# Paired turns in the projection ring, visits every six columns, and lone units on four array quarters, in a pairwise-interaction kernel

### Which function is being tuned?

```python
e = jnp.stack([tbl_f[ids[:, f]] for f in range(32)], axis=1)
pw = jnp.einsum('bpi,pij->bpj', e[:, ids_x, :], w)
z = jnp.einsum('bpj,bpj->bp', pw, e[:, ids_y, :])
h = jnp.concatenate([z, dense_ctx], axis=1)
h = jnp.maximum(h @ W_top1 + b_top1, 0.0)
h = jnp.maximum(h @ W_top2 + b_top2, 0.0)
y = h @ W_top3
```

### What does the change do?

Twins of tiles 1 to 3 are turned two at a time, right before a visit to the sums, into a slot of the ring of projections, and VectorE copies the slot into `vT` with one instruction; in the first tile they are still turned one by one, but into the ring and copied by VectorE as well. The visits come after every six column units and take the quads whose columns are at least three units old; the ring of products has ten slots instead of eight. Items of the tower stand in the middle of a stretch of six. A lone unit's four matmuls use the four 64x64 quarters of the array (two row halves by two column halves) one after the other, where before two of them shared the pair of quarters off the diagonal with the next two. The bank of the transposes (`desk_ps`) is left to the tower and the turning of the crossed sums.

```diff
-VISIT = 4
+VISIT = 6
...
-GROUP_RING, PROJ_RING, PROD_RING, CROSS_RING = 3, 3, 8, 2
+GROUP_RING, PROJ_RING, PROD_RING, CROSS_RING = 3, 3, 10, 2
 SUM_LAG = 3
-LEAD = 6
+LEAD = 5
+TOWER_VISITS = [0, 1, 2, 3, 4, 6, 8, 10]
...
+    ends = [column(n) for n in range(VISIT - 1, TILES * COLUMNS, VISIT)]
+    mids = [column(n) for n in range(VISIT // 2 - 1, TILES * COLUMNS, VISIT)]
+    turns = {}
     for t in range(1, TILES):
-        limit = None
-        for k in range(TWINS - 1, -1, -1):
-            m = TWINS - 1 - k
+        limit = ends[-1]
+        for k in range(TWINS - 2, -1, -2):
             first = min(u for u, x in enumerate(UNITS[t]) if turned_for(x) > k)
...
+            turns[spot] = ("T", t, (k, k + 1))
             limit = spot
...
+    towers = {}
+    for t in range(1, TILES):
+        spots = [s for s in mids if s[0] == t and s[1] > 1]
+        for n, v in enumerate(TOWER_VISITS):
+            towers[spots[v]] = ("M", t - 1, n - 1) if n else ("F", t - 1, 0)
...
+            n = nth(t, u)
+            if n % 2:
+                quads.append((t, n % COLUMNS // 2, place(t, u)))
+            if (t, u) in towers:
+                out.append(towers[t, u])
             if n % VISIT < VISIT - 1:
                 continue
...
+            if (t, u) in turns:
+                out.append(turns[t, u])
+            while quads and quads[0][2] + PROJ_RING <= place(t, u):
+                add_quad(out, *quads.pop(0)[:2])
...
-            def turned(t, k):
-                m = TWINS - 1 - k
-                act.wait_ge(s_turn, t * TWINS + k + 1)
-                if t:
-                    act.wait_ge(s_prod, last_use(t - 1, m) + 1)
-                act.activation(vT[:, m, 0:width(t)], desk_ps[:, 0:width(t)], ACT.Copy).then_inc(s_vt, 1)
...
                 for n in range(2):
-                    b = GROUP * h + 2 * n
-                    act.activation(v_lone[EMBED:P, n, 0:width(t)], vT[EMBED:P, b, 0:width(t)], ACT.Copy)
-                    last = act.activation(v_lone[0:EMBED, n, 0:width(t)], vT[0:EMBED, b + 1, 0:width(t)], ACT.Copy)
+
+                    part = slice((1 - n) * EMBED, (2 - n) * EMBED)
+                    for half in range(2):
+                        last = act.activation(v_lone[half * EMBED:(half + 1) * EMBED, n, 0:width(t)],
+                                              vT[part, GROUP * h + 2 * n + half, 0:width(t)], ACT.Copy)
                 last.then_inc(s_vlone, 1)
...
+            def turned(t, ks):
+
+
+                dve.wait_ge(s_turn, turn_count(t, ks[0]))
+                slot = proj[RING.index(("T", t, ks)) % PROJ_RING]
+                m = TWINS - 1 - ks[-1]
+                dve.tensor_copy(vT[:, m:m + len(ks), 0:width(t)], slot[:, 0:len(ks), 0:width(t)]).then_inc(s_vt, 1)
...
+            def free_slot(n):
+
+                if n >= PROJ_RING:
+                    kind, t, x = RING[n - PROJ_RING]
+                    if kind == "T":
+                        pe.wait_ge(s_vt, turn_count(t, x[0]))
+                    else:
+                        pe.wait_ge(s_prod, UNIT0[t] + x + 1)
+                return proj[n % PROJ_RING]
+
+            def turn(t, ks):
+                into = free_slot(RING.index(("T", t, ks)))
+                for k in ks:
+                    pe.wait_ge(*landed(t, k))
+                    at = (TWINS - 1 - k) % GROUP * P
+                    for blk in range(TILE_BLOCKS[t]):
+                        last = pe.transpose(into[:, ks[-1] - k, blk * P:(blk + 1) * P],
+                                            rows[:, group_turn(t, k) % GROUP_RING, blk, at:at + P], ident[:, :])
                 last.then_inc(s_turn, 1)
...
                 if kind == "lone":
                     for n in range(2):
-                        b = 4 * a + 2 * n
-                        pe.matmul(into[EMBED:P, n, 0:width(t)], lhsT=w_lone_sb[0:EMBED, a, n, :],
-                                  rhs=vT[0:EMBED, b, 0:width(t)], start=True, stop=True)
-                        last = pe.matmul(into[0:EMBED, n, 0:width(t)], lhsT=w_lone_sb[EMBED:P, a, n, :],
-                                         rhs=vT[EMBED:P, b + 1, 0:width(t)], start=True, stop=True)
+                        part = slice(n * EMBED, (n + 1) * EMBED)
+                        for half in range(2):
+                            last = pe.matmul(into[half * EMBED:(half + 1) * EMBED, n, 0:width(t)],
+                                             lhsT=w_lone_sb[part, a, half, :],
+                                             rhs=vT[part, GROUP * a + 2 * n + half, 0:width(t)],
+                                             start=True, stop=True)
                     last.then_inc(s_proj, 1)
                     return
...
-                if kind in "TFM":
-
-                    wait(pe, s_vt, turns)
+                if kind in "FM":
+
                     wait(pe, s_flat, flips)
```

More of the change, by code:

```diff
@@ L48 @@
 QUADS = COLUMNS // 2
-VISIT = 4
-VISITS = COLUMNS // VISIT
+VISIT = 6
 SLOTS = 16
@@ L146, in chunk_pairs @@
         return [(2 * a + n, 2 * m), (2 * a + n, 2 * m + 1)]
-    b = 4 * a + 2 * n
-    return [(2 * b + 2, 2 * b + 3), (2 * b, 2 * b + 1)]
+    return [(2 * b, 2 * b + 1) for b in (GROUP * a + 2 * n, GROUP * a + 2 * n + 1)]
 def z_row(c, half):
@@ L161, in dense_row, with column @@
     return (CROSS_BANK - 1) * P + 32 * (d // 4) + 28 + d % 4
-GROUP_RING, PROJ_RING, PROD_RING, CROSS_RING = 3, 3, 8, 2
+GROUP_RING, PROJ_RING, PROD_RING, CROSS_RING = 3, 3, 10, 2
 SUM_LAG = 3
-LEAD = 6
+LEAD = 5
+TOWER_VISITS = [0, 1, 2, 3, 4, 6, 8, 10]
 def schedule():
-    after = {}
-    mid = [(t, unit_of_column(t, n)) for t in range(TILES) for n in range(1, COLUMNS, VISIT)]
-    end = [(t, unit_of_column(t, n)) for t in range(TILES) for n in range(3, COLUMNS, VISIT)]
     def place(t, u):
         return UNIT0[t] + u
+    def column(n):
+        return n // COLUMNS, unit_of_column(n // COLUMNS, n % COLUMNS)
+    ends = [column(n) for n in range(VISIT - 1, TILES * COLUMNS, VISIT)]
+    mids = [column(n) for n in range(VISIT // 2 - 1, TILES * COLUMNS, VISIT)]
+    turns = {}
     for t in range(1, TILES):
-        limit = None
-        for k in range(TWINS - 1, -1, -1):
-            m = TWINS - 1 - k
+        limit = ends[-1]
+        for k in range(TWINS - 2, -1, -2):
             first = min(u for u, x in enumerate(UNITS[t]) if turned_for(x) > k)
[L186 to L190, removed]
-            limit = spot
[L192 to L200, removed]
+            spot = max(s for s in ends if place(*s) <= place(t, first) - LEAD and s < limit and s not in turns)
+            for m in (TWINS - 1 - k, TWINS - 2 - k):
+                assert place(*spot) >= last_use(t - 1, m), (t, k, spot, last_use(t - 1, m), UNIT0[t])
+            turns[spot] = ("T", t, (k, k + 1))
+            limit = spot
+    towers = {}
[3 more added lines that the diff above has]
+            towers[spots[v]] = ("M", t - 1, n - 1) if n else ("F", t - 1, 0)
+    out, cross, quads, turned = [], [], [], 0
     for t in range(TILES):
@@ L203, in schedule @@
             if t == 0:
-                for k in range(turned, turned_for(x)):
-                    out.append(("T", 0, k))
+                out += [("T", 0, (k,)) for k in range(turned, turned_for(x))]
                 turned = max(turned, turned_for(x))
-            lone = {h for h in range(GROUPS) if ("T", t, TWINS - 1 - GROUP * h) in out and ("L", t, h) not in out
-                    and place(t, u) >= lone_before(t, h) + SUM_LAG or x[:2] == ("lone", h)}
-            out += [("L", t, h) for h in sorted(lone) if ("L", t, h) not in out]
+            for h in range(GROUPS):
+                done = {k for e in out if e[:2] == ("T", t) for k in e[2]}
+                ready = TWINS - 1 - GROUP * h in done and place(t, u) >= lone_before(t, h) + SUM_LAG
+                if ("L", t, h) not in out and (ready or x[:2] == ("lone", h)):
+                    out.append(("L", t, h))
@@ L210, in schedule @@
             out.append(("U", t, u))
-            while waiting and place(*waiting[0]) + SUM_LAG <= place(t, u):
-                out.append(("S", *waiting.pop(0)))
+            while cross and place(*cross[0]) + SUM_LAG <= place(t, u):
+                out.append(("S", *cross.pop(0)))
             if x[0] == "cross":
-                waiting.append((t, u))
+                cross.append((t, u))
                 continue
[L216 to L219, removed]
@@ L220, in schedule @@
-            n = nth(t, u) - t * COLUMNS
+            n = nth(t, u)
[3 more added lines that the diff above has]
+                out.append(towers[t, u])
             if n % VISIT < VISIT - 1:
                 continue
[L223 to L237, removed]
+            if (t, u) in turns:
+                out.append(turns[t, u])
+            while quads and quads[0][2] + PROJ_RING <= place(t, u):
+                add_quad(out, *quads.pop(0)[:2])
@@ L240, with add_quad, turn_count @@
+    out += [("S", *w) for w in cross]
+    for q in quads:
+        add_quad(out, *q[:2])
```

(53 more changed lines are left out.)

### What did one profiled run look like?

How to read it: one execution, slowest core, us unless ns; L and a number is a source line. 1 busy time by engine, 2 the same in 40 slices (tenths; PEclk the granted TensorE clock), 3 DMA queues, 4 the chain that set the end, 5 groups by cost and what they waited for, 6 DMA issues and landing times.

```text
span 862.5 us, 14816 instructions
## 1 busy us (share of the span) xinstructions
PE 796.5 (92%) x4048; PEld 286.6 (33%) x4048; DVE 575.2 (67%) x499; ACT 602.2 (70%) x4281; POOL 484.1 (56%) x518
## 2 busy tenths in 40 slices
PE   0367999899999999999999999999999999999988
PEld 0123333333333333333333333333333333333333
DVE  0133778688885556888875556788885556888850
ACT  0011688899968568888778568897787557898762
POOL 6777777777777777637257777637347770000000
PEclk9998999999999999999999999999999999999999
DMA  8311311111111111101001111101001110000000
GB/s 312 126 26 28 100 27 28 27 27 28 29 26 27 27 30 27 24 14 28 12 18 28 27 29 27 26 11 27 15 15 28 28 29 6 1 1 2 1 0 1
DMA packets 18498, 27.86 MB, mean 32 GB/s; under 512 B 8865, under 2 KB 9137, under 8 KB 17777
## 3 DMA queue, kind: packets, MB, share of 16 engines
q0 software_dynamic: 16384, 16.81, 8.5%
q1 hardware_dynamic: 1312, 8.53, 2.6%
q10 hardware_dynamic: 720, 1.58, 0.5%
HBM read 26.87 MB, written 0.01 MB: 31 GB/s over the span
## 4 chain that ended last, share of the span: by engine, by line
PE 82%; POOL 7%; ACT 6%; issue 3%; DVE 1%; DMA 1%; DVEq 0%; ACTq 0%
PE proj L557 34%; PE z_ps L571 18%; PE proj L560 13%; POOL rows L354 7%; PE desk_ps L591 6%; ACT prod_x L431 5%; PE proj L547 3%; PE desk_ps L531 3%; PE desk_ps L598 3%; PE proj L591 1%; DVE prod L500 1%; DVE prod_x L513 0%; PE proj L598 0%; ACT vT L410 0%; DMA rows<-tbl,ids_sb 0%
## 5 line engine op out<-in xcount | busy, mean ns | idle before, releaser
L354 POOL DMA_INDIRECT rows<-tbl,ids_sb x512 | 483.4, 944 | 229.0 <-issue 153.9
L500 DVE TENSOR_TENSOR prod<-proj,vT 128x1024 f32<-128x1024 f32 x352 | 416.0, 1217 | 174.3 <-PE proj L557 173.8
L431 ACT ACTIVATE prod_x<-prod_x 128x64 f32<-128x64 f32 x2048 | 489.6, 242 | 46.4 <-DVE prod_x L513 32.8
L431 ACT ACTIVATION_READ_ACCUMULATOR prod_x<-prod_x 128x1 f32 x2048 | 385.9, 188 | 0.0
L557 PE MATMUL proj<-vT,w_sb 64*128 64x512 f32 x1408 | 364.4, 625 | 12.9 <-issue 5.8
L513 DVE TENSOR_TENSOR prod_x<-proj,rows 128x1024 f32<-128x1024 f32 x128 | 156.1, 1219 | 73.1 <-PE proj L560 68.4
L557 PEld LDWEIGHTS proj<-vT,w_sb 64*128 64x128 f32 x1408 | 129.1, 190 | 203.0 <-issue 117.0
L571 PE MATMUL z_ps<-prod,sel 128*32 128x512 f32 x1472 | 176.7, 598 | 0.0
L560 PE MATMUL proj<-w_sb,vT 64*128 64x512 f32 x512 | 138.3, 616 | 0.0
L410 ACT ACTIVATE vT<-desk_ps 128x512 f32<-128x512 f32 x64 | 37.7, 589 | 119.7 <-PE desk_ps L531 119.7
L531 PE MATMUL desk_ps<-ident,rows 128*128 128x128 f32 x256 | 44.0, 297 | 44.7 <-DMA rows<-tbl,ids_sb 42.2
(11 more groups left out here) (28 smaller groups left out, 95.3 us busy)
## 6 DMA issues: line engine op xcount, KB each, us to landing
rows<-tbl,ids_sb POOLq DMA_INDIRECT x512, 2.4
w_sb<-w_cols SPq DMA_DIRECT2D x1, 2944.0 KB, 23.7
w_sb<-w_cols SPq DMA_DIRECT2D x1, 1920.0 KB, 16.0
w_sb<-w_cols SPq DMA_DIRECT2D x1, 1408.0 KB, 11.2
w_sb<-w_cols SPq DMA_DIRECT2D x1, 1024.0 KB, 7.5
w_sb<-w ACTq DMA_DIRECT2D x1, 1024.0 KB
w_sb<-w ACTq DMA_DIRECT2D x1, 512.0 KB
w_sb<-w_cols SPq DMA_DIRECT2D x1, 384.0 KB, 3.1
```

Source lines behind the costliest of these rows:

```text
L354: pool.indirect_dma_start(rows[:, turn % GROUP_RING, blk, at:at + EMBED], None, tables[field], bass.IndirectOffsetOnAxis(ap=ids_sb[:, FIRS ...
L431: last = act.activation(x, x, ACT.Copy, accum_out=z_x[:, blk, at + p:at + p + 1])
L500: dve.tensor_tensor(prod[:, n % PROD_RING, :, 0:width(t)], proj[U % PROJ_RING][:, :, 0:width(t)], target, ALU.mult).then_inc(s_prod, 1)
```

### What were the times without the change?

| what | value |
|---|---|
| time, median of 3 runs | 866.72 us (865.59 to 866.72) |
| profiled execution: own time, span | 864.43 us, 862.5 us |
| TensorE (PE) busy | 796.5 us, 92% |
| ScalarE (ACT) busy | 602.2 us, 70% |
| VectorE (DVE) busy | 575.2 us, 67% |
| GpSimd (POOL) busy | 484.1 us, 56% |
| granted TensorE clock, mean | 0.989 of full speed |
| chain of waits that ended last | PE 82%, POOL 7%, ACT 6% |
| TensorE busy from 242 to 445 us and from 445 to 648 us | 201.31 us of 203 in each |
| VectorE busy in the same two stretches | 148.19 us and 148.14 us |
| twin units, TensorE busy (L557) | 364.4 us |
| sums of quads, TensorE busy (L571) | 176.7 us |
| crossed units, TensorE busy (L560) | 138.3 us |
| lone units, TensorE busy (L547 and L549, at the same time) | 31.2 us each |
| turns, TensorE busy (L531); copies of them by ScalarE (L410) | 44.0 us; 37.7 us |

### What was expected?

TensorE was taken to bound the kernel, busy 796.5 of 862.5 us. Terms 14 + 6 + 7 - 2 + 4 - 20 = 9 us, about 11 with ScalarE, gave 855.5 us, 8 times in 10 between 841 and 869.

### What happened to the run time?

Run time went up by 1.8%.

The kernel became slower: 881.86 us (median of four runs, 878.56 to 884.82) against 866.15 us for the kernel before (four runs), a ratio of 1.0184 with a 95% interval of 1.0135 to 1.0233: slower beyond the noise, though the interval does not settle whether by more than 2%. Two of the four executions (878.56 and 879.39 us) had a mean granted clock of 0.984, the other two (884.32 and 884.82 us) 0.973 and 0.977, and the profile is of the first. In the profiled execution the span is 876.2 us instead of 862.5 us.

The account below looks back on a forecast made before the run.

Parts of the forecast that it names:

- 62 switches less: Between units and sums on TensorE: 92 visits become about 61, each switch costs about 0.1 us, saving 6 us.
- case for slower: All runs stall and first-tile turns wait behind VectorE's products: some 20 us more, 876 us; chance of slower 0.20.
- The stall of the ring: Runs of about eight units overfill three slots between TensorE and VectorE: 0.9 us per run, 20 us lost in all.
- The lone units: 16 lone units on TensorE fall from 1.86 to about 0.96 us with four quarters at once, giving back 14.4 us.
- Turns by twos: 24 pairs of turns beside visits, estimated at 1.07 us each, save 0.3 us apiece, 7 us.
- towers: Tower items now break runs of units on TensorE, losing 24 x 0.1 = 2 us.
- waits before the towers: TensorE's waits for turns before tower items go away, gaining some 4 us.
- ScalarE's copies going to VectorE: ScalarE loses 37.7 us of copies between its sums; a little gain, taking the sum from 9 to about 11 us.
- The first tile's turns: In the first tile each single turn waits behind VectorE's products before the next unit; part of some 20 us more.

### Why was the prediction wrong?

The forecast was 11 us faster, and the kernel became 15.7 us slower by the medians.

**The main cause: visits to the sums every six column units.** A visit is a stretch in which TensorE sums products, a few quads at a time, between two runs of units. Putting it right in two steps moved the kernel from a ratio of 1.0184 to the kernel before to 0.9837, 30 us less. About half of that is a wait that the forecast did not have, the other half a stall that it had.

**The step that failed: visits were counted by their number alone.** The forecast took 92 visits becoming 61 as 62 switches less, 6 us, and treated the quads in a visit as free of waits. But the sums of 16 quads share one PSUM bank, which ScalarE copies out when it is full. With two quads to a visit a bank always ended with a visit, and the copy was hidden behind the next run of units. With mostly three, seven visits ran across a bank's end, and TensorE stood there for the whole copy: 2.60 us idle before one such quad, 10.8 us in all. With nothing changed but that a visit stops at a bank's end the kernel took 864.52 us instead of 881.86, 15.8 us less by the ratios (10 to 22); the trace shows 13.3 us of it in the later three tiles, 11.0 in the gaps themselves and 1.6 in a stretch at half the clock behind one of them. In the kernel before there was no wait on this copy, but only because the 16 quads of a bank, and the 14 of a tile's last, are multiples of two. The forecast's own case for slower, 876 us, rested on the ring and on the turns of the first tile; the bank's end was not in it.

**The stall of the ring: right, and near in size.** The forecast said that runs of about eight units, with VectorE at 1.16 us each and TensorE at 0.86, would fill the three slots between the two engines and cost 20 us, against 6 us of switches between kinds of matmul saved: a net loss of 14 us. It counted 36 such runs, seven in each later tile and fifteen in the first, and let the gathers hide a part; the trace has 28 of seven to ten units, seven in every tile, so that the sum for the first tile came near in part by luck. With the visits every four again (and no visit across a bank's end in either kernel) the time fell by 14.2 us (11 to 17; of the two traces' difference, 6 us lie in the later tiles and 7 in the first, where a different clock may hold a part). In the trace of the kernel after, 84 units went at VectorE's pace instead of 13 before, an estimated 19 us; with visits every four it was 25. That pace is 1.13 us from product to product; the forecast's 1.16 came from the busy time of three. The other candidate for this stall was VectorE's copying of the paired turns. It stayed as it was with visits every four, and the stall went, so it is not the main cause.

**The lone units: right mechanism, somewhat oversized.** Forecast 14.4 us; on the kernel before, this part alone gave 11.2 us (9 to 13). A lone unit fell from 1.86 to 1.02 us instead of 0.96, which makes 16 x 0.84 = 13.4 us, and the twelve in the later tiles show nearly whole: 193.4 us from tile to tile instead of 196.6. The four of the first tile are not seen: it took 245.2 us instead of 243.8 in the traces, at a granted clock of 0.94 instead of 0.97.

The Trainium skill ("TensorEngine Tiling (Array Packing)", Tiling Modes) lists 64x64 as four tiles that work independently; the 1.02 us for eight instructions agree. It also says there that a change of tiling mode drains TensorE; the 0.97 us of the first unit after another kind of matmul, against 0.86 in a run, fit that, though no run here shows the drain itself.

**Turns by twos, towers and ScalarE: less than was forecast.** The forecast had 11 us: 7 from turning two twins at once beside a visit, 2 lost by the towers, 4 from waits before the towers and 2 from ScalarE's copies going to VectorE. The kernel with everything changed but the visits (every four, stopping at a bank's end) stands at 0.9837, and the kernel with the lone units alone at 0.9870: 2.9 us for all of the turns, towers and copies together, and not clear of nothing (by the ends of the intervals, from 1 us more to 7 us less). The pair itself was well estimated (1.07 us, measured 1.02). In the later tiles the same two traces differ by 5.9 us (574.6 and 568.6), and the first tile gives 2.0 us back. No run takes these parts one by one, so which of them fell short stays open.

**The first tile's turns: named only in the case for slower.** There a unit that needs a new twin waits until VectorE has worked off the products ahead of the copy, up to 2.25 us. With these turns put back on ScalarE, the kernel took 874.87 us, ratio 1.0122 (1.0097 to 1.0147), against 1.0184 (1.0135 to 1.0233); the intervals overlap, so a cost of 2 to 5 us is likely and not shown.

Added up in ratios, from the kernel before: lone units -0.0130, turns and the rest -0.0033, runs of six net of fewer switches +0.0164, ends of banks inside visits +0.0183. The sum is +0.0184. Each step is a difference between two measured kernels, so it closes by construction. With the bank's end in the sum, the forecast would have said about 871 us, slower; most of the other 11 us up to the 881.86 measured are the turns and the rest (8 us less gained than forecast) and the lone units (3 us less).

### What carries over to other kernels?

When a change makes batches longer, look at what every batch crosses: a single buffer that is drained after a fixed number of items cost nothing here while that number was a multiple of the batch, and its whole drain, 1.85 to 3.66 us from quad to quad, once it was not. Waits that are absent from a profile may be absent by such a coincidence. And before saving mode switches by longer runs, set the run against the buffer's depth: here a producer at 0.86 us and a consumer at 1.13 us filled three slots in about five units, and each unit beyond that cost 0.27 us, more than the 0.2 us that two switches cost.

### What did the runs show of the hardware?

The granted clock of TensorE fell to its lower level after waits, and not only at the start. In the run with the first tile's turns back on ScalarE, TensorE stood idle for 2.77 us after a turn at 112.2 us, and the windows of that run show the clock at 0.50 right behind it (1.2 instead of 2.4 GHz). The columns are the stretch, its length, the busy time of TensorE, its weight loads, VectorE, ScalarE and GpSimd, the granted clock, and the share and rate of the DMA engines:

```profile
111.00:115.40 4.40, 1.86 (x10) 0.72 (x8) 3.48 (x4) 4.28 (x33) 3.19 (x4) 1.00 0.15 23
115.40:118.80 3.40, 3.17 (x8) 1.65 (x10) 1.05 (x1) 3.40 (x30) 2.78 (x3) 0.50 0.16 31
```

The two twin units in that window took 3.37 us instead of 1.8. In the kernel after the same happened in the tail, behind a wait of 2.74 us for ScalarE: the first product of the tower took 6.57 us to the next, the others 3.43. It happened there at a bank's end too, behind 2.41 us idle before 406.16 us (clock 0.51 from 407.5 to 411 us). Similar waits were not always followed by a slow stretch: in the kernel after, 2.60 us idle at another bank's end, before 467.53 us, and 2.25 us at the turn before 115.43 us were not. So a wait can cost more than its own length, and its length alone did not decide whether it does; what decides stays open.
